# Causal attention with scores and maxima contracted over 64-row halves of PE, and the maximum rows placed by DMA

## The chip, the cores and the metric

The kernel runs on the eight cores of one Trainium2 chip, two batches on each core; the cores exchange nothing. The metric is device time in microseconds (us) of the slowest core. TensorE is called PE, VectorE DVE, ScalarE ACT, GpSimd POOL, and SyncE, which issues DMAs, SP.

## The reference, cut to what matters

Four layers run in a row on each batch of 512 tokens by 128 features, each with a residual: a gated attention unit, a channel mix, a causal attention with 16 heads of 8 features and rotary positions, and a soft mixture of experts. The change is in the third:

```python
q, k, v = (split_heads(x @ W.T) for W in (Wq, Wk, Wv))   # 16 heads of 8
q, k = _apply_rope(q), _apply_rope(k)
scores = jnp.einsum('bhtd,bhsd->bhts', q, k) * scale
scores = jnp.where(causal[None, None], -jnp.inf, scores)
attn = jax.nn.softmax(scores, axis=-1)
out = jnp.einsum('bhts,bhsd->bhtd', attn, v)
```

## The kernel before, in words

It is one program written by hand: for each engine the order of its instructions is the order of the calls in `core_program`, and semaphores join the engines.

To keep fp32 accuracy with bf16 matmuls, q and k are split into three bf16 parts, and six pairs of parts are laid one under another: 6 x 8 = 48 rows (`KS`) for one head. A stack holds a pair of heads, one for each *side* (`SIDES` = 2): rows 0 to 47 and 48 to 95 of `q_stack` are the two heads of a pair. `k_stack` exists once for each side, and holds zeros in the other side's 48 rows, so that a matmul over 96 rows (`TOP_AT`) gives the product of one head alone. Four more rows (96 to 99) hold the negated maxima of the two heads in two bf16 parts each in `q_stack`, and ones (own side) or zeros (other side) in `k_stack`, so that a score matmul over 100 rows (`STACK_ROWS`) gives the score less its row's maximum.

The work goes in slots. A *group* is four heads, and has five *units* (`UNIT`); one slot takes one unit, 20 slots a batch, 40 in all (`LAST_TOP`), so a *period* of five slots is one group. In slot t, `slot_tensor` issues on PE: for i = 0, 1 the scores of unit t - 10 for side i and the maxima products of unit t for side 1 - i; then the causal mask on the products (`top_masks`, an accumulating matmul with the identity); then one piece of the attend product of unit t - 13 (`attend`, four heads on four 32-column strips, fp32); then, in some slots, one of the products that share a bank (`shared_products`). Among these is `top_rows`, the transpose of a group's maxima to rows, in slot 5(k+1)+1 for group k: eight transposes. The scores of group k begin in slot 5k+10 and wait for its rows.

The other engines run the same slots. DVE takes the maxima from PSUM (`take_top`, two banks on, two off) and splits them (`split_top`); ACT takes the exponential of two score banks (`take_exp`), which frees each bank for the next slot's score of the same side, copies the attend result once in a period (`keep_group`) and the maximum rows from PSUM straight into `q_stack` (`keep_top_rows`, 4 rows by 1024 columns); POOL zeroes what lies above the diagonal. In the first ten slots there are no scores yet, and batch 1's q and k are prepared between them (casts by `take_part`, and `keep_v` ahead of slot 7 on ACT). In the last slots, from 40, there are no maxima products.

SP's queue loads the inputs, fills the constant rows of `k_stack` (`load_fixed`), writes q and k parts to DRAM (`lay_out`) and reads them back as stacks (`load_stacks`); batch 1's stacks are loaded during slots 10 to 16.

Of the kernel before, what the change touches and what calls it, by code (L numbers as in the profile page):

```python
# [48 lines left out]
TOP_AT = SIDES * KS  # L49
STACK_ROWS = TOP_AT + SIDES * 2  # L50

# [669 lines left out]
def causal_attention(core, prep_space, e, late, x_before):  # L721
# [12 lines left out]
    q_stack = L.sb("q_stack", [STACK_ROWS, B, NH // 2, N], BF16)  # L734
    k_stack = L.sb("k_stack", [STACK_ROWS, SIDES, B, NH // 2, N], BF16)

# [4 lines left out]
    top_parts = L.sb("top_parts", [P, 2, T, SIDES, 2, GH // 2], BF16)  # L741
# [16 lines left out]
    row_mm, row_ok = L.sem("row_mm"), L.sem("row_ok")  # L758
    score_mm, exp_ok, causal_ok = L.sem("score_mm"), L.sem("exp_ok"), L.sem("causal_ok")
# [12 lines left out]
    FIXED_IN = 16 * 3 * SIDES  # L772
    STACK_IN, LAID_IN = 16 * 2 * 2, 16 * PARTS

    def side_rows(side):
        return slice(KS * side, KS * (side + 1))
# [4 lines left out]
    def top_rows_of(side):  # L781
        return slice(TOP_AT + 2 * side, TOP_AT + 2 * (side + 1))

# [7 lines left out]
    def load_fixed(sp):  # L791

        sp.wait_ge(ones_ok, 2)
        for side in range(SIDES):
            for rows, fill in ((top_rows_of(side), ones), (top_rows_of(1 - side), zeros), (side_rows(1 - side), zeros)):
                count, width = rows.stop - rows.start, fill.shape[-1]
                sp.dma_start(k_stack[rows, side].rearrange("r u h n -> r (u h n)").rearrange("r (i n) -> r i n", n=width),
                             fill[0:count, :].unsqueeze(1).broadcast_to([count, B * NH // 2 * N // width, width])
                             ).then_inc(ones_in, 16)
# [15 lines left out]
    def load_stacks(sp, b, half, w):  # L815
        sp.wait_ge(laid_in[w], LAID_IN * (b + 1))
        source = laid_out[b, w].rearrange("c (x s d j) n -> s (c x) d (j n)", x=2, s=4, d=DH // 2)
        for side in range(SIDES):
            stack = (q_stack, k_stack[:, side])[w]
# [72 lines left out]
    def split_top(dve, k):  # L892
# [5 lines left out]
        first, second = (top_parts[:, k % 2, :, :, part, :] for part in range(2))  # L898
# [63 lines left out]
    def take_exp(act, k):  # L962
# [3 lines left out]
        for i in range(2):  # L966
            act.wait_ge(score_mm, 2 * k + i + 1)
            nc.scalar.activation(e[:, j, i * N:i * N + N], ps[:, score_bank(k) + i, :], ACT.Exp,  # L968
                                 scale=DH ** -0.5).then_inc(exp_ok, 1)

# [5 lines left out]
    def keep_top_rows(act, k):  # L976
        b, g = divmod(k, GROUPS)
        act.wait_ge(row_mm, k + 1)
        nc.scalar.copy(q_stack[TOP_AT:STACK_ROWS, b, group_pairs(g), :], shared_bf[TOP_AT:STACK_ROWS, :].rearrange(
            "r (j n) -> r j n", n=N)).then_inc(row_ok, 1)  # L980
# [44 lines left out]
    def score(pe, k, i):  # L1025
# [3 lines left out]
        if j == 0 and i == 0:  # L1029
            pe.wait_ge(row_ok, k // UNITS + 1)  # L1030
# [138 lines left out]
    def slot_scalar(act, t):  # L1169
        if live(t - SCORE_LAG):  # L1170
            take_exp(act, t - SCORE_LAG)
# [822 lines left out]
```

## Time and profile before

| | |
|---|---|
| three runs | 243.06, 244.01, 244.13 us; median 244.01 |
| profiled execution, core 7 (slowest), first to last instruction | 242.8 us |
| spans of the eight cores | 234.0 to 242.8 us |
| PE busy | 206.8 us (85%), 1332 matmuls |
| PE weight loads | 121.6 us (50%), beside the matmuls |
| DVE busy | 166.1 us (68%) |
| ACT busy | 109.2 us (45%) |
| POOL busy | 66.2 us (27%) |

The profiled execution's own device time is not recorded apart from its span. Times within it are counted from the span's start. A matmul's duration holds its run through the array, which overlaps that of the next one, so the spacing of starts tells what it costs. An fp32 matmul of the program shows as two (x8 for the four attend matmuls of a slot). The two slot kinds of the rows below differ in how 512 columns are split: one matmul of 512, two of 128 and 384, or two of 256 (a row shows a merged pair with the shape of one of them).

### The profile page before, as it was taken

Reading aid. Unit: us, or ns where it says so; the run is one execution under the profiler, and the core shown is the slowest. Engines: PE = TensorE matmul, PEld = TensorE weight load, DVE = VectorE, ACT = ScalarE, POOL = GpSimd, SP = SyncE. Lnnn points to the kernel's source line nnn. Section 1 sums busy time; section 2 is a strip of 40 time slices with the busy share of each in tenths; the row PEclk is TensorE's granted clock in tenths of the full one; section 3 lists DMA queues with packets and bytes.
Section 4 is the critical chain, followed back from the end, with each engine's and each line's share of the span. In section 5 each row is a group of like instructions: output and inputs, shape, how many; then the busy total and the mean of one; then the engine's idle time right before and its main releaser. Section 6 shows DMA issues by size and latency. Waiting matters only on the chain.

```text
span 242.8 us, 3738 instructions; the slowest of 8 cores (234.0 to 242.8 us)
## 1 busy us (share of the span) xinstructions
PE 206.8 (85%) x1332; PEld 121.6 (50%) x1332; DVE 166.1 (68%) x446; ACT 109.2 (45%) x182; POOL 66.2 (27%) x83
## 2 busy tenths in 40 slices
PE   6657995997889488689999999998899959899970
PEld 2344572583447145344554645543335726479660
DVE  4396769178997658987677667677486952945653
ACT  2114503350046002685776767768824736074300
POOL 0381202012301106433223223235512630080101
PEclk9995999799999979999999999999999988999997
DMA  5769940000027532254000000000000000000001
GB/s 111 184 162 225 163 87 1 0 0 0 0 76 187 157 102 94 102 176 152 3 0 3 0 4 0 3 0 3 1 0 0 3 0 0 1 3 0 22 24 43
DMA packets 12186, 12.70 MB, mean 52 GB/s; under 512 B 1320, under 2 KB 9832, under 8 KB 12168
## 3 DMA queue, kind: packets, MB, share of 16 engines
q1 hardware_dynamic: 11880, 12.39, 19.7%
q8 instruction: 11, 0.18, 0.3%
q10 hardware_dynamic: 288, 0.07, 0.1%
q14 instruction: 7, 0.06, 0.1%
HBM read 7.08 MB, written 3.67 MB: 44 GB/s over the span
## 4 chain that ended last, share of the span: by engine, by line
PE 40%; DVE 6%; issue 6%; ACT 3%; POOLq 0%; POOL 0%; DVEq 0%; ACTq 0%
PE ps L1080 9%; PE ps L1039 8%; PE ps L1051 5%; PE ps L1060 2%; PE ps L1531 2%; PE ps L1495 2%; PE ps L1098 2%; PE ps L1540 2%; PE ps L1552 1%; PE ps L1513 1%; PE ps L1090 1%; DVE late_space L235 1%; PE ps L1481 1%; ACT e_space L968 1%; PE ps L1110 1%
## 5 line engine op out<-in xcount | busy, mean ns | idle before, releaser
L968 ACT ACTIVATE e_space<-ps 128x512 f32<-128x512 f32 x80 | 43.6, 600 | 15.7 <-PE ps L1039 15.4
L943 POOL TENSOR_SCALAR_AFFINE_SELECT e_space<-e_space 128x512 f32<-128x512 f32 (+1 forms) x40 | 21.8, 545 | 49.3 <-ACT e_space L968 49.2
L1051 PE MATMUL ps<-att_k_stack,att_q_stack 96*128 96x512 bf16 (+3 forms) x128 | 29.4, 303 | 5.9 <-DMA att_k_stack<-att_laid_out 4.0
L1039 PE MATMUL ps<-att_q_stack,att_k_stack 100*128 100x512 bf16 (+3 forms) x128 | 29.1, 300 | 1.4 <-ACT att_v L959 0.7
L1080 PE MATMUL ps<-e_space,att_v 128*32 128x256 f32 (+2 forms) x320 | 25.6, 391 | 1.4 <-ACT prep_space L974 1.4
L884 DVE TENSOR_REDUCE att_top<-ps 128x2 f32<-128x1024 f32 x16 | 19.4, 1223 | 6.7 <-PE ps L1060 6.7
L886 DVE TENSOR_REDUCE att_top<-ps 128x2 f32<-128x768 f32 x16 | 15.3, 956 | 9.3 <-PE ps L1060 9.3
L1039 PEld LDWEIGHTS ps<-att_q_stack,att_k_stack 100*128 100x128 bf16 x128 | 10.3, 97 | 16.1 <-issue 10.3
L1051 PEld LDWEIGHTS ps<-att_k_stack,att_q_stack 96*128 96x128 bf16 x128 | 11.9, 98 | 12.1 <-issue 5.4
L1418 POOL TENSOR_TENSOR layer_space<-layer_space 128x512 f32<-128x512 f32 x8 | 10.0, 1271 | 21.4 <-DVE layer_space L1364 21.3
L135 PE MATMUL ps<-cos 128*128 128x512 f32 x30 | 13.3, 595 | 1.3 <-DVE late_space L388 1.3
L1060 PE MATMUL ps<-att_future_bf,ident_bf 128*128 128x256 bf16 (+1 forms) x80 | 13.8, 253 | 0.0
L489 PE MATMUL ps<-layer_space 128*128 128x512 f32 (+3 forms) x32 | 10.9, 494 | 2.8 <-ACT layer_space L430 2.8
L1348 DVE TENSOR_REDUCE moe_top<-ps 128x1 f32<-128x512 f32 x16 | 10.5, 686 | 3.9 <-PE ps L1481 3.9
L889 DVE TENSOR_REDUCE att_top<-ps 128x4 f32<-128x1024 f32 x8 | 9.8, 1221 | 2.4 <-PE ps L1060 2.4
L1080 PEld LDWEIGHTS ps<-e_space,att_v 128*32 128x32 f32 x320 | 6.3, 108 | 9.6 <-issue 5.7
L948 ACT COPY prep_space<-ps 128x512 f32<-128x512 f32 x2 | 1.2, 586 | 21.8 <-PE ps L997 21.8
L955 ACT CAST prep_space<-prep_space 128x512 bf16<-128x512 f32 x8 | 4.9, 616 | 12.4 <-POOL prep_space L858 5.1
L489 PEld LDWEIGHTS ps<-layer_space 128*128 128x128 f32 x32 | 6.1, 216 | 8.0 <-issue 6.7
L1060 PEld LDWEIGHTS ps<-att_future_bf,ident_bf 128*128 128x128 bf16 x80 | 7.3, 99 | 5.4 <-issue 0.5
L1531 PE MATMUL ps<-layer_space,w 128*128 128x512 f32 x16 | 9.0, 691 | 0.7 <-ACT layer_space L1452 0.7
L135 PEld LDWEIGHTS ps<-cos 128*128 128x128 f32 x30 | 5.5, 190 | 7.7 <-issue 7.7
(197 smaller groups left out, 412.1 us busy)
## 6 DMA issues: line engine op xcount, KB each, us to landing
att_k_stack<-prep_space SPq DMA_DIRECT2D x2, 768.0 KB
att_laid_out<-prep_space SPq DMA_DIRECT2D x4, 384.0 KB, 3.1
att_q_stack<-att_laid_out SPq DMA_DIRECT2D x8, 192.0 KB
att_k_stack<-att_laid_out SPq DMA_DIRECT2D x8, 192.0 KB
att_laid_out<-prep_space SPq DMA_DIRECT2D x4, 256.0 KB, 3.3
x<-in_x SPq DMA_DIRECT2D x2, 256.0 KB, 6.0
w<-in_w SPq DMA_DIRECT2D x2, 256.0 KB, 5.8
att_laid_out<-prep_space SPq DMA_DIRECT2D x4, 128.0 KB, 2.9
```

The source lines that it names most:

```text
L135: self.nc.tensor.matmul(self.ps[:, bank, 0:operand.shape[-1]], operand[:, 0:P], operand, start=True, stop=True)
L489: last = nc.tensor.matmul(ps[:, BK_ATTN + j, kt * P:N], value[:, b, kt, j * P:j * P + P], prob[:, bank, at:at + width(kt)], start=i == 0, ...
L884: r = nc.vector.reduce_max(top[:, 3, g, :, pair], banks, AXX)
L886: nc.vector.reduce_max(top[:, 2, g, :, pair], banks[:, :, 0:3 * P], AXX)
L943: nc.gpsimd.affine_select(blocks, blocks, pattern, ALU.is_ge, 0.0, 0, -1).then_inc(causal_ok, 1)
L968: nc.scalar.activation(e[:, j, i * N:i * N + N], ps[:, score_bank(k) + i, :], ACT.Exp, scale=DH ** -0.5).then_inc(exp_ok, 1)
L1039: last = nc.tensor.matmul(ps[:, score_bank(k) + i, at:at + N - tile * P], k_stack[:, i, b, pair, tile * P:tile * P + P], q_stack[:, b, pai ...
L1051: nc.tensor.matmul(top_bank(t, i)[:, c:c + (qt + 1) * P], q_stack[0:TOP_AT, b, head // 2, qt * P:qt * P + P], k_stack[0:TOP_AT, i, b, head ...
L1060: last = nc.tensor.matmul(tiles, core.ident_bf[:, :], future_bf[:, 0:masks * P].rearrange("p (k c) -> p k c", c=P), start=False, stop=True ...
L1080: last = nc.tensor.matmul(ps[32 * h:32 * h + 32, BK_ATTN, start:end], v[:, b, tile, g * GH + h, :], src, start=piece == 0, stop=tile == 2, ...
L1348: nc.vector.reduce_max(top[:, b, i:i + 1], ps[:, BK_TOP + i % 2, :], AXX).then_inc(top_ok, 1)
L1531: nc.tensor.matmul(ps[:, BK_HIDDEN + j % 2, :], w1[:, j * P:j * P + P], slot_inT[:, :], start=True, stop=True).then_inc(hidden_mm, 1)
```

## The change

Each side gets its own half of PE's rows. `q_stack` and `k_stack` are 128 rows high; side 0 lies in rows 0 to 47 and side 1 in rows 64 to 111, and the matmuls of a side name only its 48 rows (products) or 52 (scores). Their PE tile is 64 rows by 128 columns, at row 0 or 64, where it was 128 by 128. The zero rows and the second `k_stack` are gone. The maximum rows stand under each side's 48: four rows, two for each of the group's two pairs, and `k_stack` has ones for the own pair and zeros for the other, so one set of rows serves both pairs. They are turned by four transposes of eight rows in place of eight of four, copied by ACT from PSUM to a buffer `top_rows_turned` (8 rows by 512), and brought to the stack by two DMAs that ACT issues one slot later, between the two exponentials of that slot (`place_top_rows`). The scores wait for these DMAs (`row_in`).

```diff
-TOP_AT = SIDES * KS
-STACK_ROWS = TOP_AT + SIDES * 2
+SIDE_AT = 64
+PAIRS = 2
+SCORE_ROWS = KS + 2 * PAIRS
...
-    q_stack = L.sb("q_stack", [STACK_ROWS, B, NH // 2, N], BF16)
-    k_stack = L.sb("k_stack", [STACK_ROWS, SIDES, B, NH // 2, N], BF16)
+    q_stack = L.sb("q_stack", [P, B, NH // 2, N], BF16)
+    k_stack = L.sb("k_stack", [P, B, NH // 2, N], BF16)
...
-    top_parts = L.sb("top_parts", [P, 2, T, SIDES, 2, GH // 2], BF16)
+    top_parts = L.sb("top_parts", [P, 2, T, SIDES, PAIRS, 2], BF16)
+    TOP_ROWS = SIDES * PAIRS * 2
+    top_rows_turned = L.sb("top_rows_turned", [TOP_ROWS, 2, N], BF16)
...
     def side_rows(side):
-        return slice(KS * side, KS * (side + 1))
+        return slice(SIDE_AT * side, SIDE_AT * side + KS)
+
+    def score_rows(side):
+        return slice(SIDE_AT * side, SIDE_AT * side + SCORE_ROWS)
...
         for side in range(SIDES):
-            for rows, fill in ((top_rows_of(side), ones), (top_rows_of(1 - side), zeros), (side_rows(1 - side), zeros)):
...
+            for pair in range(PAIRS):
+                for at, fill in ((pair, ones), (1 - pair, zeros[0:2, 0:N])):
+                    for_pairs = k_stack[pair_rows(side, pair), :, at::PAIRS, :].rearrange("r u h n -> r (u h) n")
+                    sp.dma_start(for_pairs, fill.unsqueeze(1).broadcast_to([2, B * NH // 2 // PAIRS, N])
+                                 ).then_inc(ones_in, 16)
...
             nc.scalar.activation(e[:, j, i * N:i * N + N], ps[:, score_bank(k) + i, :], ACT.Exp,
                                  scale=DH ** -0.5).then_inc(exp_ok, 1)
+            if i == 0:
+                place_at_slot(act, k + SCORE_LAG)
...
     def keep_top_rows(act, k):
+        act.wait_ge(row_mm, k + 1)
+        upto(act, row_in[k % 2], ROW_IN * (k // 2))
+        nc.scalar.copy(top_rows_turned[:, k % 2, :], shared_bf[0:TOP_ROWS, 0:N]).then_inc(row_ok, 1)
+
+    def place_top_rows(act, k):
+
         b, g = divmod(k, GROUPS)
-        act.wait_ge(row_mm, k + 1)
-        nc.scalar.copy(q_stack[TOP_AT:STACK_ROWS, b, group_pairs(g), :], shared_bf[TOP_AT:STACK_ROWS, :].rearrange(
-            "r (j n) -> r j n", n=N)).then_inc(row_ok, 1)
+        act.wait_ge(row_ok, k + 1)
+        for side in range(SIDES):
+            of_side = top_rows_turned[side * 2 * PAIRS:(side + 1) * 2 * PAIRS, k % 2, :]
+            act.dma_start(q_stack[top_rows_of(side), b, group_pairs(g), :],
+                          of_side.unsqueeze(1).broadcast_to([2 * PAIRS, PAIRS, N])).then_inc(row_in[k % 2], 16)
+
+    def place_at_slot(act, t):
+        if t in ROWS_PLACED:
+            place_top_rows(act, ROWS_PLACED.index(t))
...
         if j == 0 and i == 0:
-            pe.wait_ge(row_ok, k // UNITS + 1)
+            group = k // UNITS
+            pe.wait_ge(row_in[group % 2], ROW_IN * (group // 2 + 1))
...
-                                        k_stack[:, i, b, pair, tile * P:tile * P + P], q_stack[:, b, pair, tile * P:N],
+                                        k_stack[score_rows(i), b, pair, tile * P:tile * P + P],
+                                        q_stack[score_rows(i), b, pair, tile * P:N],
...
-            nc.tensor.matmul(top_bank(t, i)[:, c:c + (qt + 1) * P], q_stack[0:TOP_AT, b, head // 2, qt * P:qt * P + P],
-                             k_stack[0:TOP_AT, i, b, head // 2, 0:(qt + 1) * P], start=j == 0, stop=False,
+            nc.tensor.matmul(top_bank(t, i)[:, c:c + (qt + 1) * P],
+                             q_stack[side_rows(i), b, head // 2, qt * P:qt * P + P],
+                             k_stack[side_rows(i), b, head // 2, 0:(qt + 1) * P], start=j == 0, stop=False,
...
-        for pair in range(GH // 2):
-            for t in range(T):
-                at = pair * N + t * P
-                last = nc.tensor.transpose(shared_bf[TOP_AT:STACK_ROWS, at:at + P], top_parts[:, k % 2, t, :, :, pair],
-                                           core.ident_bf[:, :], tile_position=(0, TOP_AT))
+        for t in range(T):
+            last = nc.tensor.transpose(shared_bf[0:TOP_ROWS, t * P:t * P + P],
+                                       top_parts[:, k % 2, t, :, :, :].rearrange("p s j u -> p (s j u)"),
+                                       core.ident_bf[:, :])
...
+    ROWS_PLACED = [UNITS * (k + 1) + ROWS_AFTER + 1 for k in range(GROUPS * B)]
...
         if live(t - SCORE_LAG):
             take_exp(act, t - SCORE_LAG)
+        else:
+            place_at_slot(act, t)
```

On PE a slot with maximum rows reads as follows before: score (L1039), product (L1051), score, product, masks (L1060), attend (L1080), transposes (L1090), and then the next slot's scores.

```order
L1039 MATMUL ps<-att_q_stack,att_k_stack 128x512
L1051 MATMUL ps<-att_k_stack,att_q_stack 128x512
L1039 MATMUL ps<-att_q_stack,att_k_stack 128x512
L1051 MATMUL ps<-att_k_stack,att_q_stack 128x512
L1060 MATMUL ps<-att_future_bf,ident_bf 128x128 x2
L1080 MATMUL ps<-e_space,att_v 32x128 x4
L1090 MATMUL ps<-ident_bf,att_top_parts 4x128 x8
L1039 MATMUL ps<-att_q_stack,att_k_stack 128x128
```

The same slot of the changed kernel, where lines have moved (scores L1066, products L1079, masks L1089, attend L1109, transposes L1117):

```order
L1066 MATMUL ps<-att_q_stack,att_k_stack 128x512
L1079 MATMUL ps<-att_k_stack,att_q_stack 128x512
L1066 MATMUL ps<-att_q_stack,att_k_stack 128x512
L1079 MATMUL ps<-att_k_stack,att_q_stack 128x512
L1089 MATMUL ps<-att_future_bf,ident_bf 128x128 x2
L1109 MATMUL ps<-e_space,att_v 32x128 x4
L1117 MATMUL ps<-ident_bf,att_top_parts 8x128 x4
L1066 MATMUL ps<-att_q_stack,att_k_stack 128x128
```

The order on PE is the same; only the transposes are four of eight rows.

On ACT, ahead of the first exponentials (slots 5 to 11): the copy of group 0's maximum rows, two casts of batch 1's k, the copy of batch 1's v, and the exponentials. Before:

```order
L979 COPY att_q_stack<-ps 4x1024
L955 CAST prep_space<-prep_space 128x512 x2
L959 COPY att_v<-ps 128x64x8
L968 ACTIVATE e_space<-ps 128x512 x4
L979 COPY att_q_stack<-ps 4x1024
```

And in the changed kernel, from the same place on through group 1's rows:

```order
L993 COPY att_top_rows_turned<-ps 8x512
L967 CAST prep_space<-prep_space 128x512 x2
L971 COPY att_v<-ps 128x64x8
L1001 DMA att_q_stack<-att_top_rows_turned 4x2x512 x2
L980 ACTIVATE e_space<-ps 128x512 x4
L993 COPY att_top_rows_turned<-ps 8x512
L980 ACTIVATE e_space<-ps 128x512
L1001 DMA att_q_stack<-att_top_rows_turned 4x2x512 x2
```

Group 0's DMAs stand behind the casts and the copy of v, and every later group's between the two exponentials of the slot after its copy.

## Rows read from the trace of the kernel before

**Rows 1.** Spans and mean granted clock of the cores, the slowest one.

```profile
core 7: 242.8 us, clock 0.959
```

**Rows 2.** Stretches: length; busy PE, PEld, DVE, ACT, POOL; clock, DMA share, GB/s.

```profile
84.00:103.39 19.39, 14.68 (x85) 8.69 (x86) 15.14 (x24) 5.85 (x9) 6.58 (x6) 0.91 0.31 104
103.39:113.44 10.05, 9.44 (x81) 4.70 (x81) 8.32 (x13) 7.52 (x13) 3.48 (x7) 1.00 0.60 190
132.76:142.43 9.67, 9.63 (x99) 5.13 (x95) 7.07 (x12) 6.82 (x12) 2.73 (x6) 1.00 0.00 1
161.80:171.00 9.20, 8.11 (x82) 3.12 (x82) 7.04 (x25) 7.90 (x15) 4.91 (x8) 1.00 0.01 2
```

**Rows 3.** Timeline of PE: start, duration; slots 13 and 40 begin.

```profile
108.03 0.38 PE L1039 MATMUL ps<-att_q_stack,att_k_stack 100*128 100x128 bf16 x2 [0.60 <-ACT e_space L968]
...
161.24 0.60 PE L1039 MATMUL ps<-att_q_stack,att_k_stack 100*128 100x512 bf16 x2
```

**Rows 4.** Timeline of PE, slot 7.

```profile
99.55 0.61 PE L1051 MATMUL ps<-att_k_stack,att_q_stack 96*128 96x384 bf16 x4 [0.44 <-DVE att_top L884]
```

**Rows 5.** Timeline of PE, slot 26 with maximum rows, and the next.

```profile
132.76 0.39 PE L1039 MATMUL ps<-att_q_stack,att_k_stack 100*128 100x512 bf16 x1
132.99 0.38 PE L1051 MATMUL ps<-att_k_stack,att_q_stack 96*128 96x512 bf16 x1
...
133.64 0.28 PE L1060 MATMUL ps<-att_future_bf,ident_bf 128*128 128x128 bf16 x2
133.85 0.43 PE L1080 MATMUL ps<-e_space,att_v 128*32 128x128 f32 x8
134.11 0.61 PE L1090 MATMUL ps<-ident_bf,att_top_parts 128*4 128x128 bf16 x8
134.65 0.39 PE L1039 MATMUL ps<-att_q_stack,att_k_stack 100*128 100x128 bf16 x2
...
136.53 0.38 PE L1039 MATMUL ps<-att_q_stack,att_k_stack 100*128 100x128 bf16 x2
```

**Rows 6.** Timeline of PE, slot 5: masks, and another product behind them.

```profile
96.77 0.28 PE L1060 MATMUL ps<-att_future_bf,ident_bf 128*128 128x128 bf16 x2
96.88 0.61 PE L1463 MATMUL ps<-ident,layer_space 128*128 128x128 f32 x4
```

**Rows 7.** Timeline of ACT, slots 26, 27 and 32.

```profile
133.25 1.08 ACT L968 ACTIVATE e_space<-ps 128x512 f32<-128x512 f32 x2 [0.79 <-PE ps L1039]
134.76 1.00 ACT L979 COPY att_q_stack<-ps 4x1024 bf16<-4x1024 bf16 x1 [0.43 <-PE ps L1090]
...
146.42 0.59 ACT L974 COPY prep_space<-ps 128x512 f32<-128x512 f32 x1
```

**Rows 8.** DMA issues of lines L797, L812, L313, L309 (landing), out.

```profile
L797 SPq DMA_DIRECT2D att_k_stack<-prep_space x6: 647/1290/3188, 18.3 to 26.1; - x6
...
L812 SPq DMA_DIRECT2D att_laid_out<-prep_space x12: 332/366/1272, 68.9 to 103.9; - x12
...
DMA to landing us min/median/max: 1.9/3.1/4.8
...
L313 ACTq DMA_DIRECT2D gau_per_feature<-in_gau_vectors x1: 453/453/453, 1.3 to 1.3; - x1
...
DMA to landing us min/median/max: 3.4/6.0/8.5
...
out<-x SPq DMA_DIRECT2D x2, 256.0 KB, 2.3
```

**Rows 9.** Timeline of ACT ahead of slot 10; last row: the chain.

```profile
99.15 1.00 ACT L979 COPY att_q_stack<-ps 4x1024 bf16<-4x1024 bf16 x1 [0.39 <-PE ps L1090]
...
102.06 0.62 ACT L955 CAST prep_space<-prep_space 128x512 bf16<-128x512 f32 x1 [1.26 <-POOL prep_space L870]
...
103.30 0.09 issue
```

**Rows 10.** Timeline of PE's weight loads in slot 26.

```profile
133.21 0.10 PEld L1051 LDWEIGHTS ps<-att_k_stack,att_q_stack 96*128 96x128 bf16 x1
```

More of the change, by code:

```diff
@@ L758, in causal_attention @@
     row_mm, row_ok = L.sem("row_mm"), L.sem("row_ok")
+    row_in = [L.sem("row_even_in"), L.sem("row_odd_in")]
     score_mm, exp_ok, causal_ok = L.sem("score_mm"), L.sem("exp_ok"), L.sem("causal_ok")
@@ L771, in causal_attention @@
     shared_bf = shared.bitcast(BF16)
-    FIXED_IN = 16 * 3 * SIDES
+    FIXED_IN = 16 * SIDES * PAIRS * 2
+    ROW_IN = 16 * SIDES
     STACK_IN, LAID_IN = 16 * 2 * 2, 16 * PARTS
     def side_rows(side):
-        return slice(KS * side, KS * (side + 1))
+        return slice(SIDE_AT * side, SIDE_AT * side + KS)
+    def score_rows(side):
+        return slice(SIDE_AT * side, SIDE_AT * side + SCORE_ROWS)
     def group_pairs(g):
@@ L781, in top_rows_of, with pair_rows @@
     def top_rows_of(side):
-        return slice(TOP_AT + 2 * side, TOP_AT + 2 * (side + 1))
+        return slice(SIDE_AT * side + KS, SIDE_AT * side + SCORE_ROWS)
+    def pair_rows(side, pair):
+        first = SIDE_AT * side + KS + 2 * pair
+        return slice(first, first + 2)
     def pairs(half):
@@ L794, in load_fixed @@
         for side in range(SIDES):
-            for rows, fill in ((top_rows_of(side), ones), (top_rows_of(1 - side), zeros), (side_rows(1 - side), zeros)):
[L796 to L799, printed above, removed]
+            for pair in range(PAIRS):
[3 more added lines that the diff above has]
+                                 ).then_inc(ones_in, 16)
     def lay_out(sp, b, w, part):
@@ L818, in load_stacks @@
         for side in range(SIDES):
-            stack = (q_stack, k_stack[:, side])[w]
+            stack = (q_stack, k_stack)[w]
             sp.dma_start(stack[side_rows(side), b, pairs(half), :], source[2 * half + side]).then_inc(
@@ L897, in split_top @@
         src = top[:, :, g, :, :]
-        first, second = (top_parts[:, k % 2, :, :, part, :] for part in range(2))
+        first, second = (top_parts[:, k % 2, :, :, :, part] for part in range(2))
         nc.vector.tensor_scalar(first, src, -1.0, None, ALU.mult).then_inc(parts_ok, 1)
```

## The prediction, made before the changed kernel ran

> **What bounds the kernel now.** I read the spans of the cores first: core 7 is the slowest at 242.8 us, with a mean clock of 0.959 [rows 1]. The median of the runs is 244.01 us, 1.2 us above that span; every sum below is made on the span, and 1.2 is added at the end. Less than 0.5% (1.2 us) I count as no change a measurement of this kernel can tell.
>
> Then the stretches. In the attention loop a period of five slots takes 9.67 us, and in it PE is busy 9.63 us, DVE 7.07, ACT 6.82, POOL 2.73, the clock at its upper level (2.4 GHz) throughout [rows 2]. So PE sets the pace there. That holds from slot 13, which starts at 108.03, to slot 40, at 161.24 [rows 3]: 27 slots, 5.4 periods, 53.2 us. The slots ahead of 10 are set by DVE and by the preparation of batch 1 (DVE busy 15.1 of 19.4 us, PE waits for DVE's reductions [rows 2, 4]), and the last fourteen slots, which have no maxima, are mixed: PE 8.11 of 9.20 us, ACT 7.90 [rows 2].
>
> Inside a slot the timeline shows what PE's time is made of [rows 5]. The slot from 132.76 to 134.65 has four matmuls of 512 columns 0.22 apart (0.88 us), two masks (0.21), eight attend matmuls (0.26) and eight row transposes (0.54). Their starts, not the 0.38 us durations, are what counts, for matmuls overlap their neighbours' ends.
>
> **What the change does to PE.** Scores and maxima products get 64-row tiles: side 0 in rows 0 to 63, side 1 in rows 64 to 127. The order is score of side 0, product of side 1, score of side 1, product of side 0, so neighbours in the middle of each pair lie in different halves, and write different banks. The attend matmuls, on four column strips, already run side by side: eight of 128 columns take 0.26 us, and in turn, at the masks' pace of 0.055 for 128 columns, they would take 0.44 or more [rows 5, 6]. If the row halves do the same, then:
> - a slot with single 512-column matmuls goes from four steps of 0.22 to two: 0.44 saved, twice in a period;
> - a slot with 128+384 columns on each side: PE starts in order, so only the outer pairs overlap: 0.055 + 0.165 + 0.055 + 0.055 + 0.165 + 0.055 = 0.55 instead of 0.88: 0.33 saved, twice;
> - the slot with 256+256: six steps of 0.11 instead of eight: 0.22 saved, once.
>
> Together 1.76 us in a period. No row here shows two row halves at work together, so the bounds are 0 and 1.76; I take 1.76, because the nearest rows, the column strips, do overlap.
>
> Against it stands a new change of tile shape. The two 128-column masks take 0.11 us up to a following matmul of the same tile [rows 6], but 0.21 up to the attend matmuls, whose tile is 128 by 32 [rows 5]. A change of shape therefore costs 0.10. A slot had two (masks to attend, attend to score); now the products are 64 by 128 and the masks 128 by 128, so there are three. Five times 0.10 is 0.50 lost in a period (bounds 0 and 0.75, half as much again as the row). The Trainium skill, "TensorEngine Tiling (Array Packing)", section Key Properties, says that changing the tiling mode, not merely the tile, drains TensorE. It agrees with the 0.10 us of these rows, and it is the rule that speaks most against this change.
>
> The row transposes: 8 become 4, at 0.055 each (0.54 less 0.10 for the shape change behind them, over 8 [rows 5]): 0.22 saved. PE alone: 1.76 + 0.22 - 0.50 = 1.48 a period.
>
> **What takes part of it back: ACT.** In the slot behind a rows slot ACT is late. Before, its 4x1024 copy starts 0.11 us behind that slot's start (134.76 against 134.65 [rows 5, 7]) and takes 1.00, then come two exponentials, 1.08 together, and the group's copy, 0.59 [rows 7]. Now it is 8 rows by 512 columns; by the 0.59 us of the 512-column copies it ends 0.4 earlier. But the rows slot is shorter: 1.89 - 0.44 + 0.10 - 0.22 = 1.33 us. Its exponentials start 0.49 behind its start (133.25 against 132.76 [rows 5, 7]) and end 1.6 behind it, 0.27 into the next slot. So the copy runs from 0.3 to 0.9 and the next exponential to 1.45, and two DMA issues stand ahead of the second one. They begin when the copy is done, at 0.9. An issue holds its queue 0.33 at the least, 0.37 in the median, and 0.45 in the one ACT row shown [rows 8]; I take 0.4 each, 0.8 together: the second exponential starts at 1.75 and ends at 2.3, and PE starts some 0.09 behind a release [rows 9]. The next slot begins at 1.88 - 0.33 + 0.10 = 1.65 and its second score wants that bank 0.27 later, at 1.92. That is a wait of 0.47 on PE, with the products, masks and attends of that slot queued behind it; with the 0.09 by which the same happens one slot earlier, 0.55. It is 0.25 if the issues cost nothing (lower bound) and 0.75 at 0.5 each. By then ACT has caught up (period load 5 x 1.09 + 0.59 + 0.59 + 0.3 = 6.9 of 8.7). DVE, 7.07, also fits.
>
> Net: 1.48 - 0.55 = 0.93 a period, so 5.4 x 0.93 = **5.0 us** gained, the period going from 9.67 to about 8.7.
>
> **The maximum rows' way.** Once they were written straight into the stack; now a score must wait for a DMA placed three slots ahead. Small DMAs land 1.9 to 3.1 us after their issue, the output's 2.3 [rows 8]. In the loop the second issue starts 1.3 into its slot and lands by 3.6 (4.4 at the longest); the score wants it three slots on, 5.2 at 8.7/5 a slot. Hidden, with 0.8 or more to spare. Two places have less cover:
> - Group 0. The copy ran at 99.15, but behind it stand two casts and the copy of v, the last cast held until 102.06 [rows 9], and ahead of the DMA in ACT's order. If ACT issues past waiting instructions, landing is at 99.75 + 0.8 + 2.3 = 102.9, ahead of the 103.39 at which the score starts. If the queue is held until 102.06, it is 102.1 + 0.8 + 2.3 = 105.2: 1.8 late, all of it on PE's path, with every later product behind it. No row tells which. I take 0.6.
> - Group 1. Its DMA falls into 104 to 114 us, where the DMA engines are busy 0.60 with batch 1's stacks [rows 2]. Landings of loads in heavy traffic took up to 8.5 us [rows 8], and the cover is some 4 us. I take 0.3 (0 to 2).
>
> **The rest.** Two zero fills of 768 KB and four small ones of 32 KB leave SP's queue for eight of 16 KB. They were issued from 18.3 us and nobody waited for them [rows 8]; the first that could is the rotation of batch 0, much later. Nothing. In slots 0 to 9 PE waits for reductions (0.44 us ahead of 99.55 [rows 4]), which hides both the saving and two shape changes of 0.10; without that cover it would be 0.22 saved, 0.20 lost. Slots 10 to 12 are paced by ACT too: 0. The tail (slots 40 to 53): pairs of scores save up to 0.22 a slot with no added shape change, the last rows cost 0.22 less, the last copy 0.4 less, the issues 0.3 more; ACT is busy 7.90 of 9.20 there [rows 2], so I take 0.3 of at most 2.
>
> Sum: -5.0 + 0.6 + 0.3 - 0.3 = -4.4 on the span, 238.4, and with 1.2 around it **239.6 us**.
>
> **The rivals.**
> - Waits eat it. Held issues at group 0 (1.8), slow landings at group 1 (1 to 2) and 0.75 instead of 0.55 a period (1.1): 241.3 to 243.6. For it: a DMA on a queue full of waiting work is new here, and the cover at group 1 is thin. Against: only the first two places lack it.
> - Everything hides. Issues overlap the exponential and the shape change runs beside the long starts: 0.4 to 0.6 a period more, 1 to 2 in the tail: 235.5 to 237.5.
> - The halves don't overlap (the change doesn't do what it says), the slower side. Each slot then keeps 0.88 and pays the third shape change: 0.50 - 0.22 = 0.28 a period, 1.5 us, and 0.9 for the DMAs: 246.4. Place: the four matmuls at the head of each of 27 slots. It decides once a period's pairs save less than 0.28 + 0.9/5.4 = 0.45 of the 1.76. Against it: the attend strips.
> - Weight loads come bare. If a weight load could run only beside a matmul of the other row half, the same-half neighbours, 1 in a 512 slot and 5 or 4 in the others, 16 a period, would each show a load of 0.10 us: 1.6, more than the 0.93 left: 0.67 lost in each of 5.4 periods, 3.6, and 0.6 for the rest: 248.2. But at 133.21 a load over the same rows starts with a matmul still running (the 0.38 from 132.99) [rows 5, 10], so I give it 2 in 100. The Trainium skill, "TensorE: Matmul & The Clock Gate", section The mechanism, states that such loads overlap only where the row group differs; the trace of before does not agree.
>
> **How the numbers follow.** My forecast 0.58 (own range 238 to 241.3), waits 0.17, everything hides 0.12, no overlap 0.10, bare loads 0.02, others 0.01. The range 236.3 to 243.3 leaves out the two slower cases and the far ends of the two beside mine, some 0.2. Faster by over 0.5% (below 242.8): 0.58 + 0.12 + most of the waits, 0.82. Within it 0.07, slower 0.11.
>
> **What would show it.** Score and product matmuls of one slot in two starts 0.22 apart, not four; masks 0.1 later behind them; a period of 8.7 us with PE still busy over 90% and a wait of some 0.5 for an exponential in the slot after the rows' copy; DMA issues of 0.4 on ACT; the first score at about 104 us. I am wrong if products start 0.22 apart one by one, if the first score comes at 105 or later, or if scores in the loop wait for a DMA.

## The result, and where the time went

The changed kernel took 246.47 us in the median of 4 runs (246.13 to 246.71), the kernel before, beside it on the same chip, 244.07 (243.06 to 244.79): a ratio of 1.015, 95% interval 1.0086 to 1.0215. It is slower by 1.5%; 239.6 was predicted, with 243.3 as the upper end. In the comparisons below executions in which one die was disturbed are left out, and where too few were left, no ratio is given but the times themselves. (TensorE is PE in the rows, ScalarE ACT, SyncE SP.)

The slowest core of the profiled execution, where [rows 1] had 242.8:

```profile
core 6: 244.3 us, clock 0.901
```

All rows of after are core 6's. The stretches, columns as in [rows 2]: ahead of the first score, the loop's first 8 us, one period of five slots, the last slots:

```profile
84.00:105.17 21.17, 14.71 (x80) 6.22 (x81) 16.56 (x27) 5.22 (x9) 7.11 (x6) 0.81 0.36 113
105.17:113.44 8.27, 7.57 (x46) 2.29 (x48) 4.82 (x6) 4.99 (x9) 2.10 (x4) 0.50 0.59 189
128.21:137.05 8.84, 8.04 (x92) 3.21 (x91) 6.97 (x12) 6.26 (x13) 2.73 (x5) 1.00 0.01 4
161.41:171.00 9.59, 7.48 (x74) 2.49 (x74) 7.00 (x28) 6.64 (x14) 5.23 (x8) 0.88 0.01 3
```

A period is 8.84 us and no longer 9.67, as predicted (8.7), with PE busy 8.04. But the first score stands at 105.17, and behind it the granted clock is 0.50, the lower level (1.2 GHz), where [rows 2] had 1.00.

The slot with maximum rows and the next, to be laid beside [rows 5]:

```profile
126.89 0.39 PE L1066 MATMUL ps<-att_q_stack,att_k_stack 52*128 52x512 bf16 x1
126.90 0.60 PE L1079 MATMUL ps<-att_k_stack,att_q_stack 48*128 48x512 bf16 x2
127.12 0.38 PE L1066 MATMUL ps<-att_q_stack,att_k_stack 52*128 52x512 bf16 x1
127.44 0.28 PE L1089 MATMUL ps<-att_future_bf,ident_bf 128*128 128x128 bf16 x2
127.65 0.42 PE L1109 MATMUL ps<-e_space,att_v 128*32 128x128 f32 x8
127.89 0.39 PE L1117 MATMUL ps<-ident_bf,att_top_parts 128*8 128x128 bf16 x4
128.21 0.23 PE L1066 MATMUL ps<-att_q_stack,att_k_stack 52*128 52x128 bf16 x1
128.22 0.33 PE L1079 MATMUL ps<-att_k_stack,att_q_stack 48*128 48x384 bf16 x1
128.28 0.32 PE L1066 MATMUL ps<-att_q_stack,att_k_stack 52*128 52x384 bf16 x1
```

Score and product start together (126.89, 126.90), the second pair 0.22 behind; the masks come 0.32 after that pair, 0.22 of columns and 0.10 of shape change; the transposes take 0.32 instead of 0.54; the slot takes 1.32 us (the working gave 1.33). The halves do overlap.

What PE waits for in the loop:

```profile
105.17 0.58 PE L1066 MATMUL ps<-att_q_stack,att_k_stack 52*128 52x512 bf16 x1 [2.49 <-DMA att_q_stack<-att_top_rows_turned]
111.17 0.28 PE L1066 MATMUL ps<-att_q_stack,att_k_stack 52*128 52x128 bf16 x1 [0.70 <-ACT e_space L980]
122.11 0.23 PE L1066 MATMUL ps<-att_q_stack,att_k_stack 52*128 52x128 bf16 x1 [0.81 <-ACT e_space L980]
167.50 0.64 PE L1109 MATMUL ps<-e_space,att_v 128*32 128x256 f32 x8 [1.93 <-ACT prep_space L988]
```

The third repeats every period (130.94, 139.78, 148.62). ACT's own timeline shows why, first ahead of the first score, where [rows 9] had the direct copy, then in the period:

```profile
98.58 0.57 ACT L993 COPY att_top_rows_turned<-ps 8x512 bf16<-8x512 bf16 x1 [0.31 <-PE ps L1117]
...
100.94 0.62 ACT L967 CAST prep_space<-prep_space 128x512 bf16<-128x512 f32 x1 [1.26 <-POOL prep_space L882]
100.95 1.25 ACTq L1001 DMA_DIRECT2D att_q_stack<-att_top_rows_turned  x1
101.46 0.58 ACT L971 COPY att_v<-ps 128x512 f32<-128x512 f32 x1
102.56 0.68 ACTq L1001 DMA_DIRECT2D att_q_stack<-att_top_rows_turned  x1
...
119.51 0.56 ACT L993 COPY att_top_rows_turned<-ps 8x512 bf16<-8x512 bf16 x1
119.98 0.58 ACT L980 ACTIVATE e_space<-ps 128x512 f32<-128x512 f32 x1
120.10 1.30 ACTq L1001 DMA_DIRECT2D att_q_stack<-att_top_rows_turned  x2
121.45 0.60 ACT L980 ACTIVATE e_space<-ps 128x512 f32<-128x512 f32 x1 [0.89 <-PE ps L1066]
```

The rows were ready at 99.15, but group 0's first issue begins at 100.95, when the last of the casts ahead of it is released: the queue is held. And an issue takes 0.65 (over all sixteen: 632/642/1246 ns, least, median, most), not 0.4.

To see how all cores share in this I took, from each core's timeline, the start of the masks of slots 0, 9, 10, 16 and 39, and its end. Medians over eight cores, in us; the sum leaves out what lies ahead of slot 0, which scatters by some 7 us from core to core:

| kernel | 0 to 9 | 9 to 10 | 10 to 16 | 16 to 39 | 39 to end | sum |
|---|---|---|---|---|---|---|
| before | 14.70 | 1.93 | 10.07 | 46.03 | 82.34 | 155.1 |
| after | 16.12 | 3.98 | 12.12 | 41.91 | 83.73 | 157.9 |
| x1: before, rows by DMA | 14.70 | 5.04 | 12.09 | 48.86 | 83.00 | 163.7 |
| x2: after, fill doubled | 16.30 | 4.22 | 12.24 | 41.99 | 83.55 | 158.3 |
| x5: group 0 issued early | 16.52 | 3.12 | 11.66 | 41.91 | 84.82 | 158.0 |
| x10: x5, fill doubled | 16.30 | 3.33 | 11.33 | 42.00 | 84.97 | 157.9 |
| x11: group 0 alone by SP | 16.57 | 1.82 | 12.44 | 41.91 | 85.11 | 157.9 |
| x12: groups 1 to 7 by SP | 16.52 | 3.95 | 10.62 | 37.99 | 79.86 | 148.9 |
| x3: all by SP | 15.58 | 1.89 | 9.90 | 37.98 | 81.56 | 146.9 |
| x13: x3 again | 16.26 | 1.82 | 10.13 | 37.98 | 81.55 | 147.7 |
| x4: x3, fill doubled | 16.29 | 1.39 | 9.28 | 37.99 | 81.49 | 146.4 |
| x14: x4 again | 16.83 | 1.40 | 9.41 | 37.99 | 80.83 | 146.5 |
| x8: x4, woven | 16.38 | 1.39 | 9.84 | 37.93 | 81.63 | 147.2 |
| x9: x4, same half | 16.25 | 1.40 | 9.26 | 39.59 | 81.55 | 148.0 |

The column 16 to 39 agrees over the cores within 0.03 us in most rows. There the change gained 4.12; it lost 1.4, 2.05, 2.05 and 1.4 in the other four: 2.8 in all, about the 2.4 between the two medians of runs.

The first and the last column hold steps that an edit need not have made, for the granted clock differs there from core to core of one execution. Core 0 and core 7 of x13 (tails of 81.53 and 79.85 us) from 29.5 us behind the masks of slot 39 on, 20 us each:

```profile
180.00:200.00 20.00, 16.99 (x78) 10.24 (x76) 12.69 (x38) 9.28 (x15) 3.97 (x4) 0.91 0.00 1
```

```profile
182.18:202.18 20.00, 16.89 (x92) 11.05 (x91) 14.28 (x40) 9.18 (x15) 4.10 (x5) 1.00 0.00 1
```

Seven cores of x12 have the shorter tail and seven of x13 the longer one, so that 1.7 us between two rows' tails can be this and nothing else.

### The profile page after: what moved, and what is told of

It is laid out like the page before. It is cut to its first block, busy times and chain, and to the rows that moved or that the text cites. A ratio compares the mean times of both kernels' runs of the same rounds, so it can differ in the third digit from the quotient of the medians.

```text
span 244.3 us, 3695 instructions; the slowest of 8 cores (236.8 to 244.3 us)
## 1 busy us (share of the span) xinstructions
PE 200.9 (82%) x1297; PEld 106.9 (44%) x1300; DVE 165.8 (68%) x446; ACT 104.8 (43%) x182; POOL 66.4 (27%) x83
## 4 chain that ended last, share of the span: by engine, by line
PE 32%; DVE 8%; issue 7%; ACT 6%; ACTq 2%; DMA 1%; POOLq 0%; POOL 0%; DVEq 0%
PE ps L1109 7%; PE ps L1066 5%; ACT e_space L980 4%; PE ps L1089 3%; PE ps L1079 2%; PE ps L1562 2%; ACTq L1001 2%; PE ps L1526 2%; PE ps L1571 2%; PE ps L1583 1%; PE ps L1544 1%; PE ps L1126 1%; DVE late_space L236 1%; DMA att_q_stack<-att_top_rows_turned 1%; PE ps L1512 1%
## 5 line engine op out<-in xcount | busy, mean ns | idle before, releaser
L980 ACT ACTIVATE e_space<-ps 128x512 f32<-128x512 f32 x80 | 44.3, 598 | 25.1 <-PE ps L1066 24.2
L1066 PE MATMUL ps<-att_q_stack,att_k_stack 52*128 52x512 bf16 (+3 forms) x128 | 27.0, 331 | 7.3 <-ACT e_space L980 3.9
L1079 PE MATMUL ps<-att_k_stack,att_q_stack 48*128 48x512 bf16 (+3 forms) x128 | 26.2, 331 | 5.4 <-DMA att_k_stack<-att_laid_out 3.4
L1109 PE MATMUL ps<-e_space,att_v 128*32 128x256 f32 (+2 forms) x320 | 27.7, 421 | 2.7 <-ACT prep_space L988 2.7
L1066 PEld LDWEIGHTS ps<-att_q_stack,att_k_stack 52*128 52x128 bf16 x128 | 8.1, 97 | 25.4 <-issue 14.9
L1449 POOL TENSOR_TENSOR layer_space<-layer_space 128x512 f32<-128x512 f32 x8 | 10.1, 1276 | 21.2 <-DVE layer_space L1395 21.0
L1089 PE MATMUL ps<-att_future_bf,ident_bf 128*128 128x256 bf16 (+1 forms) x80 | 15.5, 280 | 0.0
L1079 PEld LDWEIGHTS ps<-att_k_stack,att_q_stack 48*128 48x128 bf16 x128 | 7.9, 97 | 9.6 <-issue 5.8
L1109 PEld LDWEIGHTS ps<-e_space,att_v 128*32 128x32 f32 x320 | 6.5, 112 | 11.2 <-issue 4.0
L1089 PEld LDWEIGHTS ps<-att_future_bf,ident_bf 128*128 128x128 bf16 x80 | 4.7, 100 | 12.0 <-issue 12.0
```

The costliest lines, as they stand in the source:

```text
L1066: last = nc.tensor.matmul(ps[:, score_bank(k) + i, at:at + N - tile * P], k_stack[score_rows(i), b, pair, tile * P:tile * P + P], q_stack[ ...
L1079: nc.tensor.matmul(top_bank(t, i)[:, c:c + (qt + 1) * P], q_stack[side_rows(i), b, head // 2, qt * P:qt * P + P], k_stack[side_rows(i), b, ...
L1089: last = nc.tensor.matmul(tiles, core.ident_bf[:, :], future_bf[:, 0:masks * P].rearrange("p (k c) -> p k c", c=P), start=False, stop=True ...
L1109: last = nc.tensor.matmul(ps[32 * h:32 * h + 32, BK_ATTN, start:end], v[:, b, tile, g * GH + h, :], src, start=piece == 0, stop=tile == 2, ...
```

## The experiments

My first theory was two costs of the maximum rows' way (group 0's late DMA, and ACT's issues) and a third of its own, the clock: with products of half the length PE has little to do in slots 5 to 9, so the clock falls and stays low until about 117.

**The DMA way alone (x1).** The kernel before, with full-height matmuls, but rows copied to a buffer and placed by ACT's two DMAs:

```
-        nc.scalar.copy(q_stack[TOP_AT:STACK_ROWS, b, group_pairs(g), :], shared_bf[...]).then_inc(row_ok, 1)
+        nc.scalar.copy(top_rows_turned[k % 2][TOP_AT:STACK_ROWS, :], shared_bf[TOP_AT:STACK_ROWS, :]).then_inc(row_ok, 1)
...
+            if i == 0:
+                place_at_slot(act, k + SCORE_LAG)
```

> The kernel before with one part of the change alone: full-width matmuls and zero rows stay, but the maximum rows go through a buffer (the copy stays 4 rows by 1024) and two DMAs on ACT's queue in the next slot, between its two exponentials. If the rows' way costs what the changed kernel's trace shows (an issue of 0.64 us, so two of them hold the second exponential back), group 0's first score comes about 1.8 us late and each period gains about 0.8 us in a wait for that exponential: 1.8 + 5.4 x 0.8, about 250 us. If the clock fell because PE waited for group 0's DMA, it falls here too and the time is 252 or more. If the clock fell because the halved products leave PE idle, it stays up here.

Measured: 252.25 to 253.11 us against 242.12 to 244.9, ratio 1.0384 (1.0288 to 1.048). The way of the rows costs some 9 us by itself (8.6 by the table), and the change as a whole then stands 6.5 below x1 (252.9 to 246.47; 5.8 by the table). Not all of that is the halves' doing, for x1's copy is still 4 by 1024 and takes 1.00 us, where the change's takes 0.57. Two of PE's waits in it, on core 6 (the buffers of x1 lie where `cos` and `sin` were):

```profile
100.77 0.38 PE L1058 MATMUL ps<-att_q_stack,att_k_stack 100*128 100x512 bf16 x1 [3.00 <-DMA att_q_stack<-cos]
...
117.89 0.39 PE L1058 MATMUL ps<-att_q_stack,att_k_stack 100*128 100x128 bf16 x2 [0.55 <-ACT e_space L972]
```

**The clock alone (x2).** After, with the products of slots 0 to 9 issued twice. The second issue starts each bank anew, so the maxima stay what they were; where an expectation says they would be wrong, that is a mistake.

```
+        if t < SCORE_LAG:
+            for i in range(2):
+                top_products(pe, t, 1 - i)
```

> The changed kernel, with the maxima products of slots 0 to 9 issued twice (the second writes the same values again), so that PE is occupied there about as long as before the change. Theory clock: the lower clock from about 96 to 117 us comes from the halved work of PE in slots 5 to 9; with the work doubled the clock stays at its upper level longer, slots 10 to 16 take some 9.5 us instead of 12.9, and the time is about 243. Theory rows' way: the clock fell because PE stood waiting for group 0's DMA, which is unchanged here; then 246.5 and the clock still low behind slot 10.

Measured: 245.57 to 246.71, ratio 1.0108 (1.0032 to 1.0183), which overlaps after's interval. On core 6 the clock stayed up until 102.4, where after's fell at 100.5; it fell while PE waited for group 0's rows. More work in the fill does not help while the wait is there.

**The issues in another queue (x3, x13), and with the doubled fill (x4, x14).** SP issues all sixteen: group 0's behind the third laying out of batch 1, group 1's between the stack loads, the others behind them.

```
                 for n, (w, part) in enumerate(LAY_OUT[b]):
                     att.lay_out(sp, b, w, part)
+                    if b == 1 and n == 2:
+                        att.place_top_rows(sp, 0)
...
+            for k in range(2, GROUPS * B):
+                att.place_top_rows(sp, k)
```

> The changed kernel, with the DMAs of the maximum rows issued from SP's queue instead of ACT's: group 0's among batch 1's writes to DRAM, group 1's between its two halves of stack loads, the others behind. Theory rows' way: the wait of 1.8 to 2.5 us ahead of slot 10 and most of the 0.8 us a period go, 4 to 5 us together: about 242. If only the clock matters, slots 5 to 9 are as short as in the changed kernel, the clock falls again, and at most the 0.8 a period is won in the stretch at the upper clock, about 243.5.

> Both: the rows' DMAs from SP and the products of slots 0 to 9 issued twice. If the two costs are separate and both real, 246.5 - 4 - 3, about 239 to 240, which is what the prediction gave for the halves with cheaper waits. If one of the two theories is wrong, it equals the better of the other two kernels.

> The changed kernel with all sixteen DMAs issued by SyncE, the same kernel as x3_rows_by_sp once more, since few of its executions could be compared then: span 232 to 233, time 234 to 236, 0.96 to 0.97 of the kernel before, if that run told the size rightly; 0.98 or more if its profiled execution was lucky.

> The same with the products of slots 0 to 9 issued twice, as x4_sp_and_fill, once more. If the stretch at half pace between 97 and 104 costs what two profiled executions showed, 2 us less than the run beside it: 232 to 234. Rival (the clock's short dip there is hidden by the waits it stands between): the same time as the run beside it. The second issue starts each bank anew, so that the maxima stay what they were; what was written of wrong maxima before was a mistake.

Measured: spans 232.4 and 234.3 (x3, x13), 230.2 and 235.0 (x4, x14), where after's is 244.3 and before's 242.8. Times: x3 234.17 and x4 232.08 (one execution each), x13 236.01 and 236.85, x14 236.34 and 236.67; before 242.12 to 244.9 beside x3 and x4, 242.79 and 244.15 beside the others. That is well below the 242 expected of x3; with x13, some 10 us by the table go with the issues of all groups (157.9 to 147.7), where I had put 4 to 5. From slot 16 to slot 39 PE waits neither for a DMA nor for an exponential. SP's own row shows that its issues are as long, 1.4 us for two; only nobody stands behind them:

```profile
100.53 1.42 SPq L999 DMA_DIRECT2D att_q_stack<-att_top_rows_turned  x2
```

Core 6 from the masks of slot 10 to those of slot 16 (x3, then x4):

```profile
102.65:112.77 10.12, 10.12 (x79) 3.46 (x77) 7.87 (x13) 6.76 (x14) 3.13 (x6) 0.65 0.62 164
```

```profile
97.16:106.36 9.20, 7.74 (x78) 2.71 (x76) 8.24 (x13) 6.75 (x14) 3.13 (x6) 1.00 0.63 179
```

With the doubled fill the clock stays up from slot 9 to slot 16 on all cores of x4 and on five of x14; that is worth 1.1 us there in both pairs (11.79 and 11.95 in x3 and x13, 10.67 and 10.81 in x4 and x14). In whole runs on one chip the rival held: 236.01 and 236.85 us against 236.34 and 236.67. In these stretches the clock is a small part.

**Group 0's DMAs earlier in ACT's queue (x5), and with the doubled fill (x10).**

```
                 KEPT[what](act, k)
+                if what == "rows" and k == 0:
+                    place_top_rows(act, 0)
```

> The changed kernel with one edit: ScalarE issues group 0's two DMAs right behind its copy of their rows, ahead of the casts of that and the next slot; the other groups' DMAs stay where the change has them. Theory A (three separate costs: group 0's DMAs late, 0.81 us of ScalarE's issues in each period, the clock at its lower level from slot 5 on): TensorE's 2.5 us before the first score goes, first score at 102.5 to 103.5; with the wait gone the clock comes back by about 108, as in the run with the rows placed by SyncE, and not at 117; the 0.81 us a period stays. Span 244.3 less 2.5, less some 4.5 for ten fewer microseconds at half pace: 236 to 238, time 238 to 240. Theory B (the wait is not the reason why the clock stays low, the short products of slots 5 to 9 alone are): only the wait goes, span 241 to 242.5, time 243 to 245, and half pace still until about 114. Theory C (the first score was late by the lower clock itself, not by the DMA): nothing goes, 246.5.

> The changed kernel with group 0's two DMAs issued by ScalarE right behind its copy, and the products of slots 0 to 9 issued twice (the second time into the same banks: the maxima of these slots are wrong by that, the time is not); all later DMAs stay in ScalarE's queue. Theory A (separate costs): no wait for the first score and no stretch at half pace between 96 and 120, so that what is left above the version with both the SyncE queue and doubled products (span 230.2) is ScalarE's issues, 0.81 us in each of some five periods: span 234 to 235, time 236 to 237.5. Rival (ScalarE's issues cost nothing once the clock stays up, since the waits of the changed kernel came from the half pace): span 230 to 231, time 232 to 233. Rival (doubling does not hold the clock, it was the SyncE queue): 240 or more.

Measured: x5 245.41 and 247.54, ratio 1.0139 (1.004 to 1.0237), x10 243.37 to 246.91, ratio 1.0106 (1.0053 to 1.0158): no gain, and theory A fell for both. ACT's rows of x5 on core 6, then PE's first score:

```profile
98.21 0.57 ACT L993 COPY att_top_rows_turned<-ps 8x512 bf16<-8x512 bf16 x1 [0.18 <-PE ps L1117]
98.82 1.92 ACTq L1001 DMA_DIRECT2D att_q_stack<-att_top_rows_turned  x2
100.83 0.62 ACT L967 CAST prep_space<-prep_space 128x512 bf16<-128x512 f32 x1 [2.05 <-issue]
```

```profile
103.92 0.58 PE L1066 MATMUL ps<-att_q_stack,att_k_stack 52*128 52x512 bf16 x1 [1.61 <-ACT att_v L971]
```

The 1.92 us of issues now stand ahead of the casts and the copy of v, for which the score waits as well: one wait of 1.61 took the place of one of 2.49. From slot 9 to 16 that wins 1.3 us (14.78 for 16.10); the table has 1.1 more in x5's tail and 0.4 more in slots 0 to 9, which lie ahead of the edit, and these are the columns with the clock's steps. The queue is full there, and its order changes little.

**Which issues cost: group 0's (x12 keeps only these with ACT) or the others' (x11).** Both halves of x3's edit apart, on one chip.

> The changed kernel, but group 0's two DMAs are issued by SyncE behind the third laying out of batch 1; those of the other seven groups stay with ScalarE. Theory (the queue of ScalarE is full ahead of the first score: copy, two casts, the copy of v, so that 1.3 to 1.9 us of issues in it are paid in full wherever they stand, and the wait then keeps the clock down): the first score has no wait of over 0.5 us, the stretch at half pace ends by 108 to 110 as in the run with all DMAs on SyncE, and what is left above that run (span 232.4) is 0.81 us in each of five periods and 1.1 at the end: 4 to 5 us. Span 236.5 to 237.5, time 238.5 to 240. Rival (the start costs little, the issues of the periods are the loss): span 241 or more. Rival (the issues of the periods are nothing, the start is all): 232 to 233.

> The changed kernel, but the DMAs of groups 1 to 7 are issued by SyncE, and only group 0's two stay where the change has them in ScalarE's queue. Same theory: TensorE waits 2.5 us for group 0's rows, half pace until about 117, and the periods run without the wait of 0.81 us, at 8.0 to 8.2 us instead of 8.83: span 244.3 less 4 to 5, 239 to 240.5, time 241 to 243. With the run of the other half of the edit it adds to what both halves together gave (244.3 to 232.4). Rival (the start is all): 244 to 245. Rival (the start costs little): 234 to 236.

Measured: x11 247.44 and 247.94, x12 238.05 to 240.16. PE's longest wait in slots 10 to 16 of each, on core 6 (x11's is in slot 12):

```profile
110.87 0.28 PE L1066 MATMUL ps<-att_q_stack,att_k_stack 52*128 52x128 bf16 x1 [1.54 <-ACT e_space L980]
```

```profile
106.94 0.58 PE L1066 MATMUL ps<-att_q_stack,att_k_stack 52*128 52x512 bf16 x1 [2.48 <-DMA att_q_stack<-att_top_rows_turned]
```

In x11 2.16 us are won before slot 10; 0.32 of them are lost again in slots 10 to 16, where group 1's issues now cause a longer wait, 1.38 in the tail and 0.45 in slots 0 to 9, where the edit isn't. x12 keeps group 0's wait of 2.48 and most of the stretch at the lower clock (below, after and then x12, from the masks of slot 9 to those of slot 16), and is 9 us faster than x11.

```profile
102.07:118.60 16.53, 13.34 (x85) 3.69 (x83) 10.06 (x15) 7.22 (x14) 3.87 (x7) 0.53 0.38 122
```

```profile
103.85:118.42 14.57, 12.09 (x85) 3.81 (x83) 9.80 (x15) 7.19 (x15) 3.97 (x7) 0.58 0.47 139
```

So groups 1 to 7 make the loss: taking them out of ACT's queue gives 8.9 of the 10.1 us between after and x13 (157.9, 148.9, 147.7), or 7.2 if the 1.7 by which x12's tail is shorter than x13's is put down to the clock. I had expected 4 to 5. Group 0's wait costs 2.6 from slot 9 to 16 where the other groups are with SP (14.57 in x12, 11.95 in x13), and 1.8 where they are with ACT (16.10 in after, 14.26 in x11); the sums hide it, since the tails go the other way. In whole runs x12's median lies 2.2 above x13's.

**The order on PE (x8, x9), on top of x4.** x8 alternates the matmuls of both halves one by one; x9 puts each score beside the product of its own half:

```
-                top_products(pe, t, 1 - i)
+                top_products(pe, t, i)
```

> The version with the DMAs issued by SyncE and the products of slots 0 to 9 issued twice (the maxima of these slots are wrong by that), and in each slot the score matmuls of one half and the product matmuls of the other issued by turns, one of each, and not all of one and then all of the other. Theory (each pair of neighbours on opposite halves overlaps, so a slot's matmuls take as long as one half's columns): the slots with a split product go from 0.55 to 0.44 us ahead of their masks, the slot of four 256-column products from 0.55 to 0.44 to 0.5: 0.3 us less in a period of 8.2, five to six periods: span 228.5 to 229, time 230 to 231. Rival (a half's queue already runs ahead past the other's, so that order of issue is nothing within a slot): the starts stay 0.55 us ahead of the masks, span 230.2, time 232. Rival (by turns each matmul waits for its own bank's writer): slots longer than 0.55, over 233.

> The version with the DMAs issued by SyncE and the products of slots 0 to 9 issued twice, but each score matmul is followed by the product of the same half, no longer by that of the other half. Theory (the gain of the change is that neighbours in the queue lie on different halves and overlap; one that waits for its own half holds all behind it): a slot runs score, product with the other score, product: three steps for two, 0.66 us for 0.44 ahead of the masks, 0.22 us in each of 30 slots: 6.6 us more, span 236 to 237, time 238 to 239. Rival (TensorE runs each half on its own, whatever the order of issue): no change, span 230.2, time 232. Rival (nothing overlaps but weight loads): no change either, and starts stay 0.2 apart in both.

Measured: x8 232.59 to 234.7 us, ratio 0.962 (0.9546 to 0.9694); x9 237.12 (236.33 to 238.53), ratio 0.9754 (0.9677 to 0.9831). Weaving changes 37.99 to 37.93 in slots 16 to 39, the rival's "nothing". The same half costs 1.6 there and not some 5 (23 slots of 0.22): two slots of five pay, the split slot behind the maximum rows (0.84 ahead of its masks for 0.63) and the first of the 512-column slots (0.72 for 0.54; core 0):

```profile
130.76 0.56 PE L1064 MATMUL ps<-att_q_stack,att_k_stack 52*128 52x512 bf16 x2
130.99 0.55 PE L1077 MATMUL ps<-att_k_stack,att_q_stack 48*128 48x512 bf16 x2
131.48 0.29 PE L1087 MATMUL ps<-att_future_bf,ident_bf 128*128 128x128 bf16 x2
```

Both expectations were too simple: PE doesn't take the matmuls of both halves strictly in order of issue, so that most slots run alike in either order.

## Why the prediction was wrong

- **Overlap of the halves: right, and sized too low.** 1.76 a period was taken; 512-column slots save the 0.44 of the working, but a split slot runs in 0.45 ahead of the shape change in one of two cases (0.55 taken), and the 256-column slot in 0.45 (0.66 taken), since matmuls of one half pass waiting ones of the other. Together 0.44 + 0.44 + 0.35 + 0.43 + 0.43 = 2.09. In x13, whose core 6 has no wait of PE here, these are the two kinds of split slot and their masks:

```profile
131.14 0.23 PE L1064 MATMUL ps<-att_q_stack,att_k_stack 52*128 52x128 bf16 x1
...
131.77 0.39 PE L1087 MATMUL ps<-att_future_bf,ident_bf 128*128 128x256 bf16 x2
...
132.67 0.23 PE L1064 MATMUL ps<-att_q_stack,att_k_stack 52*128 52x128 bf16 x1
...
133.22 0.39 PE L1087 MATMUL ps<-att_future_bf,ident_bf 128*128 128x256 bf16 x2
```

- **Shape change (0.50) and transposes (0.22): right in size, one change not counted.** 2.09 - 0.50 + 0.22 = 1.81 is what x13 shows: a period of 7.86, 1.80 less than the 9.66 to 9.67 of before. A sixth change of shape stands between the fp32 product that turns a group's result and the score behind it (0.59 us from start to start in x13, 0.49 before); another slot's attends are 0.11 closer to their next score (0.57 for 0.68), for a reason that no run shows, and the two cancel by luck.
- **ACT's issues in the period: right place, too small.** Taken 0.4 each from SP's median of 0.37 and one ACT row, measured 0.65. The first line of [rows 8] had warned of it and was passed over: six small DMAs into `k_stack` that held SP's queue for 647 ns at the least and 1290 in the median. The wait taken at 0.55 costs 0.97 (8.83 less 7.86). With the overlap's surplus this nearly cancels, which is luck: 0.83 a period for 0.93, and 4.12 us in slots 16 to 39 where 23 slots of 0.93/5 give 4.3.
- **Group 0: the upper bound came, its terms did not.** The queue was held, the score at 105.17 (bound 105.2); I took 0.6 of the 1.8, and 9 to 10 lost 2.05. That the bound fits to 0.03 is luck: the cast was released at 100.94 and not 102.06, the two issues took 2.29 with the gap between them (100.95 to 103.24) and not 0.8, and the landing 1.9 and not 2.3. The text named 105 as the mark of being wrong.
- **Group 1, slots 10 to 16: failed.** Taken: 0.3 for a slow landing, 0 for slots 10 to 12, a gain behind them. No landing was late. ACT was: it had the issues too, ahead of exponentials (0.70 at 111.17). Of the 2.05 lost, 1.5 goes with the issues of groups 1 on (12.12 to 10.62 in x12); and of what x12 still has, 1.2 goes with the lower clock and group 0's wait (x14: 9.41).
- **The tail: failed, in sign.** 0.3 less was taken though [rows 2] had ACT busy 7.90 of 9.20 us there. Before, the wait for ACT's copy was

```profile
166.96 0.64 PE L1080 MATMUL ps<-e_space,att_v 128*32 128x256 f32 x8 [1.03 <-ACT prep_space L974]
```

  Now it is 1.93 at 167.50, and the clock fell behind it (0.88 in 161 to 171): +1.4. With SP issuing the tail is 2.2 shorter than after's in x13 and 3.9 in x12 (81.55, 79.86), of which 1.7 is the step of the clock shown above.
- **Slots 0 to 9: +1.4, not foreseen; it is the clock, and why it falls there more often stays open.** In 3 of 8 cores of before and 5 of 8 of after this stretch is some 1.4 to 2 us longer. The masks of slot 0 to those of slot 2 on core 5 of after, then on core 6:

```profile
82.29:85.94 3.65, 3.52 (x20) 1.50 (x19) 3.41 (x8) 0.59 (x1) 0.00 (x0) 1.00 0.34 108
```

```profile
85.76:90.91 5.15, 5.10 (x20) 1.99 (x19) 3.27 (x4) 0.59 (x1) 0.00 (x0) 0.67 0.30 83
```

  Over all 112 profiled cores the granted clock of slots 0 and 1 is 0.50 to 0.75 in the 80 longer ones and 1.00 in the 32 others. The longer ones are 6 of 16 with full-height products and 74 of 96 with half-height ones, doubled or not, so that the amount of work in the fill isn't the reason. In x13 this loss stays (16.26), while 9 to 10, 10 to 16 and the tail are back at before's or below (1.82, 10.13, 81.55).

The step that failed is "What takes part of it back: ACT", carried on in "The rest": the price of ACT's issues was charged to PE only in steady periods and for group 0. Where ACT already set the pace (the start of the loop, the tail) it was taken as nothing. Predicted -4.4 on the span; the stretches give -4.1 where that working was done and +6.9 elsewhere. No rival had it: "waits eat it" named the right mechanism, but with slow landings in place of issues, and stopped at 243.6. The clock, for which no term stood, is second: the 1.4 of slots 0 to 9, and 1.1 from slot 9 to 16 (x4 and x14 against x3 and x13).

The Trainium skill, "DMA: Bandwidth & Descriptors", section Issuing engines are not separate DMA queues, says that spreading DMAs over engines saves only the sequencer's time to issue them, which is usually small beside the DMA. The rows agree with the first half; here the small part was the whole: 1.3 us of ACT in each group, 7.2 to 8.9 us of the kernel. The Trainium skill, "TensorE: Matmul & The Clock Gate", section The mechanism, has matmuls start strictly in order. In the rows of after the product at 128.22 starts ahead of the score at 128.28 that is issued before it, and x8 and x9 behave accordingly; the measurement decides.

## What to carry to other kernels

A DMA was paid on the engine that issued it: add its issue time (0.65 us here, in ACT's queue and in SP's) to that engine's busy time in every stretch, above all those where the engine is already the one waited for, and give it to an engine for which nobody waits. Where a queue holds waiting instructions, a DMA behind them left only when the last was released (100.95), and moving it ahead delayed those instead (x5). A gain worked out in the steady loop says nothing of start and tail: here the loop was forecast to 0.2 us, in part by luck, and the rest missed by 7.

## What the runs showed beyond that

- Two row halves of 64 run side by side with starts 0.01 us apart, and a matmul of a free half passes one issued earlier for the busy half.
- The change of tile shape costs 0.10 us in every case seen, between masks and attends, between products and masks, and between an fp32 product of the full array and a score.
- Between slots 9 and 16 the granted clock stood at its lower level for 12 to 16 us on the cores of after, 10 to 14 in x2 and x12, 7 to 10 in x3 and x13, 3 to 7 in x1, and not at all in x4 (each core's stretch times twice what its mean granted clock lacks of 1). So both the wait for group 0's rows and the halved products of the fill lengthen it. With the doubled fill and no wait it is still no certainty: three cores of x14 and two of x9 fell, in slots 10 to 16.
- The halves with SP issuing beat both kernels: with doubled fill and woven matmuls (x8) the time is 0.962 of before.
